# Two head groups per score pass on opposite halves of the array, the stacks of two batches by DMA, and another order of the front: a decoder layer on 8 cores

## The chip, the cores and the metric

One Trainium2 chip, 8 cores. The 32 batches are split four to a core, with no exchange between cores. The metric is the device time in microseconds of the slowest core, lower is better.

## What is computed

A pre-norm decoder layer on x (32, 128, 256): causal self-attention, cross-attention to ctx with a side matrix added to the logits, and a gated feed-forward with ternary weights and rounded activations. All in float32.

```python
# 16 heads of 16; LN is a layer norm without weights
q, k, v = heads(LN(x) @ Wq.T), heads(LN(x) @ Wk.T), heads(LN(x) @ Wv.T)
x = x + softmax(causal(q @ k.T / 4)) @ v @ Wo.T
q2 = (LN(x) @ Wq2.T + bq) / 4
k2 = ctx @ Wk2.T + bk
v2 = k2 @ Wv2.T + bv
x = x + softmax(q2 @ k2.T + side, masked) @ v2 @ Wo2.T + bo
x = x + bitlinear(silu(bitlinear(LN(x), gate)) * bitlinear(LN(x), up), down)
```

## The kernel before

A core has 8 units: self-attention of batches 0 to 3 (u = 0 to 3), then cross-attention of the same (u = 4 to 7). A unit has 16 heads in four groups of four. Scores are exact to about float32 by splitting: q and k are each held as a float16 lead and a float16 rest, and the four slots of 16 rows (lead and rest of q against lead and rest of k) make a contraction of 64 rows. The tile stack holds them: heads 0 to 7 on partitions 0 to 63, heads 8 to 15 on 64 to 127. stack_self is filled by pick_self, 16 matmuls with selection matrices for each batch and each of q and k, and two copies out of PSUM (picked_lead on ACT, picked_rest on DVE). stack_cross gets its keys through DRAM (store_parts, load_stack) and its queries by pick_queries, which is the same 16 matmuls.

Each unit's scores are computed twice. scores(u, g) gives plain scores to one of the two banks s_bank, from which DVE takes the row maxima (row_max). split_max, turn_max on TensorE and maxima on ACT turn the negative maxima into nm_t, 32 rows (16 heads, lead and rest). turned_scores(u, g) gives the transposed scores to one of the two banks st_bank: the mask or the side bias (L456, L458 or L461), minus the maxima by a matmul of 32 rows with head_rows (L464), and the 64-row product (L468). ACT takes the exponential twice (p_hi in float16, p_full in float32), POOL their difference p_lo, and weighted_values multiplies by the values, three matmuls of 17 columns a head.

The order of the work is written out by hand on each engine: a front, then step(t) for t = 0 to 6, then last_steps. step(t) has the turned scores of unit t, the plain scores of unit t + 1, the values and output projection of unit t - 1, and what comes after unit t - 2: the queries of cross-attention (turn_query_rows, cross_queries, pick_queries) or the feed-forward's first products (turn_ffn_rows, gate_up). The engines meet by semaphores. The two batches of a pair share a front: row_stats and normed_rows (DVE), pair_rstd (POOL), turn_rows (TensorE), row_lead (ACT), row_rest (DVE), pair_major (q and k).

The TensorE order of a step before:

```python
turned_scores(t, 0); scores(t + 1, 0); weighted_values(t - 1, 2)
scores(t + 1, 1); turned_scores(t, 1)
# t == 0: pick_self(2, 1); t == 1: pick_self(3, 0); then turn rows
weighted_values(t - 1, 3); scores(t + 1, 2); turned_scores(t, 2)
# cross_queries or gate_up
turn_y(t - 1); weighted_values(t, 0); scores(t + 1, 3); turned_scores(t, 3)
project(t - 1); turn_max(t + 1); pick_queries(t - 2); weighted_values(t, 1)
```

Of the kernel before, what the change touches and what calls it, by code (L numbers as in the profile page):

```python
# [33 lines left out]
P = 128  # L34
# [20 lines left out]
PART_OF_SLOT = {"q": (0, 0, 1, 1), "k": (0, 1, 0, 1)}  # L55
# [17 lines left out]
ROWS_ON_ACT = (1, 2, 3)  # L73
SUMS_STEP = {2: (0, 1), 5: (2,)}
# [39 lines left out]
def build(nc, a):  # L114
    with ExitStack() as ctx:
# [18 lines left out]
        head_bits = sb("head_bits", [2 * H, H * P], U16)  # L134
# [4 lines left out]
        minus_half, eps_col = sb("minus_half", [P, B], F32), sb("eps_col", [P, 1], F32)  # L139
        ones = sb("ones", [P, P], F32)  # L140
        bias_k, bias_k_scaled, bias_v = sb("bias_k", [P, KT], F32), sb("bias_k_scaled", [P, KT], F32), sb("bias_v", [P, D], F32)
# [20 lines left out]
        k_full, v_full, k_split = ctx_t, h, h_split  # L162
# [6 lines left out]
        scratch_k2 = nc.dram_tensor("parts_k2", (2, D, TOK), F16).ap()  # L169

# [7 lines left out]
        nm_t = [sb(f"nm_t{j}", [2 * H, T], BF16) for j in range(2)]  # L178
# [22 lines left out]
        k2_stored, k2_in, out_done = sem("k2_stored"), sem("k2_in"), sem("out_done")  # L201
        pick_ps, pick_act, pick_dve = sem("pick_ps"), sem("pick_act"), sem("pick_dve")
        q2s_ps, q2s_act, q2s_dve = sem("q2s_ps"), sem("q2s_act"), sem("q2s_dve")
        filler_set, const_set, ones_set, bias_scaled, ident_ready = sem("filler_set"), sem("const_set"), sem("ones_set"), sem("bias_scaled"), sem("ident_ready")
# [5 lines left out]
        k2_full, kr_hi, kr_lo, k2_hi, k2_lo = sem("k2_full"), sem("kr_hi"), sem("kr_lo"), sem("k2_hi"), sem("k2_lo")  # L210
# [26 lines left out]
        def picked(name, which, k, b):  # L237

            return stack[name][:, which, k * H4:(k + 1) * H4, b * T:(b + 1) * T]
# [24 lines left out]
        def pick_banks(b, which):  # L264

            if b == 0 and which:
                return bank[2], bank[0]
            if b < 2:
                return bank[2:4] if which else bank[4:6]
            return bank[6:8] if b == 2 else bank[5:7]  # L270
# [12 lines left out]
        def _(sp):  # L283
# [14 lines left out]
            sp.dma_start(w_raw[:, 1, :, :], a[WEIGHTS[1]].rearrange("(k p) n -> p k n", p=P)).then_inc(w_in[WEIGHTS[1]], 16)  # L298
# [7 lines left out]
            sp.dma_start(head_bits[:, :], a["head_bits"]).then_inc(masks_in, 16)  # L306
            sp.dma_start(ctx_t[:, :, :], a["ctx_t"].rearrange("(k p) t -> p k t", p=P)).then_inc(c_in, 16)
            for j in range(3, len(WEIGHTS)):
# [11 lines left out]
            sp.dma_start(bias_q[:, :], a["bq"]).then_inc(misc_in, 16)  # L320
            sp.dma_start(bias_o[:, :], a["bo"].partition_broadcast(P)).then_inc(misc_in, 16)
            sp.dma_start(wo["wo2"][:, :, :], a["wo2"].rearrange("(k p) n -> p k n", p=P)).then_inc(misc_in, 16)
            sp.dma_start(ffn_b[:, :].rearrange("p (k n) -> p k n", n=INNER),
                         a["up"].rearrange("(k p) n -> p k n", p=P)).then_inc(ffn_in["up"], 16)

            sp.wait_ge(w_lo, 4)
            sp.dma_start(ffn_a.rearrange("p (k n) -> p k n", n=INNER),
                         a["gate"].rearrange("(k p) n -> p k n", p=P)).then_inc(ffn_in["gate"], 16)
            sp.wait_ge(k2_lo, KT)
# [18 lines left out]
        def _(pe):  # L348
# [61 lines left out]
            def scores(u, g):  # L410

                out = s_bank[g % 2]
                wait(pe, max_done, u * NG + g - 1)
                if g == 0:
                    wait(pe, mt_ready, u)
                    if is_cross(u):
# [4 lines left out]
                        pe.wait_ge(ident_ready, 1)  # L424
                    else:
                        pe.wait_ge(pick_act, 2 * (u + 1))
                        pe.wait_ge(pick_dve, 2 * (u + 1))
                        if u == 0:
                            pe.wait_ge(masks_in, 48)
                for j in range(HG):  # L430
                    hd = g * HG + j
                    nc.tensor.matmul(out[:, j * T:(j + 1) * T], stack_of(u, 0, hd), stack_of(u, 1, hd), start=(j == 0),  # L432
                                     stop=False, skip_group_check=True)
                if is_cross(u):
                    last = nc.tensor.matmul(out[:, :], ident_r[:, :], over_heads(pos_n[:, u % B, :]),  # L435
                                            start=False, stop=True, skip_group_check=True)
                else:
                    last = nc.tensor.matmul(out[:, :], ident_bf, over_heads(causal[:, 0, :]),  # L438
                                            start=False, stop=True, skip_group_check=True)
                last.then_inc(s_ready, 1)  # L440
# [6 lines left out]
            def turned_scores(u, g):  # L447

                out = st_bank[g % 2]
                wait(pe, exp_done, u * NG + g - 1)  # L450
                if g == 0:
                    pe.wait_ge(mt_ready, u + 1)
                    if is_cross(u):
                        pe.wait_ge(post_lo, 1)
                if is_cross(u):
                    nc.tensor.matmul(out[:, :], ident_r[:, :], over_heads(pos_hi[:, u % B, :]),  # L456
# [143 lines left out]
            def step(t):  # L600
# [18 lines left out]
                if prev:  # L619
                    weighted_values(t - 1, 3)  # L620
# [846 lines left out]
```

## Time and profile before

| | us |
|---|---|
| median of 3 runs | 148.13 (147.57 to 148.71) |
| the profiled execution, whole | 149.82 |
| its slowest core, from first to last instruction | 148.0 |
| TensorE busy on it | 137.5 (93%) |
| DVE, ACT, POOL busy on it | 100.4, 93.5, 75.1 |
| the 128 matmuls of 32 rows (L464), covered time | 12.6 |
| the 256 matmuls of 64 rows (L432, L468), covered time | 25.2 |

Times inside the profile are microseconds from the start of the span. Covered time is the union of overlapping instructions: matmuls are pipelined, so the duration of one is longer than the distance to the next.

### The profile page before, as it was taken

Reading aid. Unit: us, or ns where it says so; the run is one execution under the profiler, and the core shown is the slowest. Engines: PE = TensorE matmul, PEld = TensorE weight load, DVE = VectorE, ACT = ScalarE, POOL = GpSimd, SP = SyncE. Lnnn points to the kernel's source line nnn. Section 1 sums busy time; section 2 is a strip of 40 time slices with the busy share of each in tenths; the row PEclk is TensorE's granted clock in tenths of the full one; section 3 lists DMA queues with packets and bytes.
Section 4 is the critical chain, followed back from the end, with each engine's and each line's share of the span. In section 5 each row is a group of like instructions: output and inputs, shape, how many; then the busy total and the mean of one; then the engine's idle time right before and its main releaser. Section 6 shows DMA issues by size and latency. Waiting matters only on the chain.

```text
span 148.0 us, 3523 instructions; the slowest of 8 cores (144.2 to 148.0 us)
## 1 busy us (share of the span) xinstructions
PE 137.5 (93%) x1393; PEld 96.3 (65%) x1398; DVE 100.4 (68%) x244; ACT 93.5 (63%) x181; POOL 75.1 (51%) x83
## 2 busy tenths in 40 slices
PE   6659999999999999999999999999999999688982
PEld 2237988866666786776776767687666566444651
DVE  2556547865488855479389649527956899989862
ACT  3041555445698677678972687355696486789960
POOL 1143215468558754755748436554334975625330
PEclk9995999999999999999999999999999999999999
DMA  2899898920004980000003500000000000000112
GB/s 90 216 263 268 176 255 231 332 104 0 0 7 142 173 111 4 4 0 2 4 0 113 175 0 0 4 0 0 7 0 0 4 0 0 0 0 4 38 35 71
DMA packets 8800, 10.49 MB, mean 71 GB/s; under 512 B 1328, under 2 KB 7472, under 8 KB 8656
## 3 DMA queue, kind: packets, MB, share of 16 engines
q1 hardware_dynamic: 8368, 9.94, 26.0%
q10 hardware_dynamic: 416, 0.33, 0.8%
q8 instruction: 11, 0.18, 0.5%
q14 instruction: 5, 0.04, 0.1%
HBM read 9.21 MB, written 1.05 MB: 69 GB/s over the span
## 4 chain that ended last, share of the span: by engine, by line
PE 79%; DVE 6%; ACT 5%; DMA 5%; issue 2%; SPq 0%; DVEq 0%; ACTq 0%
PE bank L403 8%; PE bank L468 7%; PE bank L464 7%; PE bank L432 7%; DMA x<-in_x 5%; PE bank L505 5%; PE bank L435 5%; PE bank L374 4%; PE bank L392 4%; PE bank L438 3%; PE bank L456 3%; PE bank L531 3%; PE bank L458 3%; PE bank L461 2%; PE bank L486 2%; PE bank L571 2%
## 5 line engine op out<-in xcount | busy, mean ns | idle before, releaser
L1302 POOL TENSOR_TENSOR p_lo<-p_full,p_hi 128x512 f16<-128x512 f32 x32 | 37.4, 1170 | 34.3 <-ACT p_full L753 34.3
L751 ACT ACTIVATE p_hi<-bank 128x512 f16<-128x512 f32 x32 | 19.1, 597 | 22.6 <-PE bank L468 22.3
L983 DVE TENSOR_REDUCE neg_max<-bank 128x4 f32<-128x512 f32 x32 | 21.6, 686 | 12.5 <-PE bank L435 9.0
L753 ACT ACTIVATE p_full<-bank 128x512 f32<-128x512 f32 x32 | 19.0, 593 | 0.0
L464 PEld LDWEIGHTS bank<-nm_t,head_bits 32*128 32x128 bf16 x128 | 7.1, 93 | 11.3 <-issue 11.3
L464 PE MATMUL bank<-nm_t,head_bits 32*128 32x128 bf16 x128 | 12.6, 217 | 0.0
L351 PE MATMUL bank<-filler 128*128 128x512 bf16 x32 | 10.5, 464 | 1.6 <-DVE filler L1225 1.5
L505 PE MATMUL bank<-wo,yt 128*128 128x256 f32 x32 | 9.0, 404 | 1.0 <-ACT yt L757 1.0
L1347 POOL TENSOR_TENSOR c<-c,gate 128x512 f32<-128x512 f32 x5 | 6.5, 1317 | 5.5 <-DVE gate L1060 5.5
L403 PE MATMUL bank<-q_parts,pick 128*128 128x128 f16 x128 | 8.5, 220 | 0.0
L435 PE MATMUL bank<-pos_n,ident_r 128*128 128x512 f32 x16 | 8.0, 500 | 0.0
L403 PEld LDWEIGHTS bank<-q_parts,pick 128*128 128x128 f16 x128 | 7.3, 98 | 0.8 <-DVE v_self L1221 0.3
L351 PEld LDWEIGHTS bank<-filler 128*128 128x128 bf16 x34 | 3.7, 114 | 5.1 <-issue 2.4
L456 PE MATMUL bank<-pos_hi,ident_r 128*128 128x512 f32 x16 | 6.9, 432 | 0.0
L1217 DVE CAST stack_self<-bank 128x512 f16<-128x512 f32 x8 | 5.5, 685 | 2.1 <-PE bank L403 2.1
L505 PEld LDWEIGHTS bank<-wo,yt 128*128 128x128 f32 x32 | 5.4, 190 | 2.2 <-ACT yt L757 1.2
L807 ACT ACTIVATE tanh<-bank,gate_scale 128x512 f32<-128x512 f32 x8 | 5.5, 690 | 1.6 <-PE bank L571 1.2
L486 PE MATMUL bank<-v_self,p_hi 128*128 128x17 f16 x64 | 6.4, 172 | 0.0
L488 PE MATMUL bank<-v_self,p_lo 128*128 128x17 f16 x64 | 6.4, 171 | 0.0
L487 PE MATMUL bank<-v_self,p_hi 128*128 128x17 f16 x64 | 6.4, 171 | 0.0
L458 PE MATMUL bank<-pos_lo,ident_r 128*128 128x512 f32 x16 | 6.3, 395 | 0.0
L468 PE MATMUL bank<-stack_cross 64*128 64x128 f16 x64 | 6.3, 219 | 0.0
(188 smaller groups left out, 380.9 us busy)
## 6 DMA issues: line engine op xcount, KB each, us to landing
ffn_b<-in_up SPq DMA_DIRECT2D x1, 1024.0 KB, 9.3
w_raw<-in_gate SPq DMA_DIRECT2D x1, 1024.0 KB, 7.9
stack_cross<-parts_k SPq DMA_DIRECT2D x8, 128.0 KB, 5.0
w_raw<-in_down SPq DMA_DIRECT2D x1, 1024.0 KB, 5.6
x<-in_x SPq DMA_DIRECT2D x2, 256.0 KB, 5.7
w_raw<-in_wk SPq DMA_DIRECT2D x2, 256.0 KB, 8.7
pick<-in_pick SPq DMA_DIRECT2D x2, 256.0 KB, 8.3
w_raw<-in_wv SPq DMA_DIRECT2D x2, 256.0 KB, 9.2
```

Of the source, the lines that this page charges most:

```text
L351: nc.tensor.matmul(out[:, :], filler[:, 0:P], filler[:, :], start=True, stop=True, skip_group_check=True)
L403: last = nc.tensor.matmul(banks[k][:, j * T:(j + 1) * T], pick[:, which, j, s, :], src[:, s, k, :], start=(s == 0), stop=(s == 1))
L435: last = nc.tensor.matmul(out[:, :], ident_r[:, :], over_heads(pos_n[:, u % B, :]), start=False, stop=True, skip_group_check=True)
L456: nc.tensor.matmul(out[:, :], ident_r[:, :], over_heads(pos_hi[:, u % B, :]), start=True, stop=False, skip_group_check=True)
L458: nc.tensor.matmul(out[:, :], ident_r[:, :], over_heads(pos_lo[:, u % B, :]), start=False, stop=False, skip_group_check=True)
L464: nc.tensor.matmul(out[:, j * T:(j + 1) * T], head_rows[:, g * HG + j, :], nm_t[u % 2][:, :], start=False, stop=False, skip_group_check=True)
L468: last = nc.tensor.matmul(out[:, j * T:(j + 1) * T], stack_of(u, 1, hd), stack_of(u, 0, hd), start=False, stop=(j == HG - 1), skip_group_c ...
L505: last = nc.tensor.matmul(w_bank[:, D:2 * D], yt[:, k, :], w[:, k, :], start=(k == 0), stop=(k == KT - 1))
L751: nc.scalar.activation(p_hi[:, g * HG:(g + 1) * HG, :], rows, ACT.Exp)
L753: nc.scalar.activation(p_full[g % 2][:, :, :], rows, ACT.Exp).then_inc(exp_done, 1)
L983: nc.vector.tensor_reduce(neg_max[:, g * HG:(g + 1) * HG], s_bank[g % 2][:, :].rearrange("p (h t) -> p h t", t=T), AXX, ALU.max, negate=Tr ...
L1302: nc.gpsimd.tensor_tensor(p_lo[:, g * HG:(g + 1) * HG, :], p_full[g % 2][:, :, :], p_hi[:, g * HG:(g + 1) * HG, :], ALU.subtract).then_inc ...
```

## The change

- The stack of self-attention for batches 2 and 3 comes through DRAM (store_self, load_self) in place of four pick_self with their copies. Which of lead and rest sits in which slot is changed (PART_OF_SLOT), and the order of the weights' columns.
- plain_scores and turned_scores work on two groups at once, one with heads on partitions 0 to 63 and one on 64 to 127 (GROUP_AT = 0, 2, 1, 3), their matmuls taking turns; each waits for both banks to be free. The mask or bias comes first in plain_scores.
- nm_t and head_bits have 128 rows; rows 32 to 127 are set to zero by DVE at the start.
- All first weights are queued on SP, wq1 between the halves of x. The eps addition goes from DVE to POOL, and POOL's weight splits wait for the normed rows. Key pair 0 is ahead of turn_rows(1).
- In step: pick_queries goes ahead of project and turn_max, exps(t, 1) and exps(t, 3) to other places, the key parts of cross-attention are taken from PSUM without the scaled copy k_full, and side_bias, key_masks and others move into steps 0 to 2.

The diff, cut:

```diff
+GROUP_AT = (0, 2, 1, 3)
+ROW_PARTS = ((2 * H, 4 * H), (4 * H, 8 * H))
-        head_bits = sb("head_bits", [2 * H, H * P], U16)
+        head_bits = sb("head_bits", [P, H * P], U16)
-        nm_t = [sb(f"nm_t{j}", [2 * H, T], BF16) for j in range(2)]
+        nm_t = [sb(f"nm_t{j}", [P, T], BF16) for j in range(2)]
+            def store_self(which):
+                n = "qk"[which]
+                for i, s in enumerate(BLOCKS[n]):
+                    sp.dma_start(scratch_1[which][i].rearrange("(p k) t -> p k t", k=KT),
+                                 part[n + "1"][:, s, :, 2 * T:4 * T]).then_inc(self_stored, 16)
+            def load_self(which):
+                for half in range(H2):
+                    for i, first in enumerate(FIRST_BLOCK["qk"[which]]):
+                        base = half * STACK + 2 * i * DH
+                        rows = scratch_1[which][first:first + 2].rearrange("s (d a h) t -> a (s d) h t", a=H2, h=H8)[half]
+                        sp.dma_start(stack["self"][base:base + 2 * DH, which, :, 2 * T:4 * T], rows).then_inc(self_in, 16)
...
+            sp.wait_ge(q_lo, PAIRS)
+            store_self(0)
+            sp.wait_ge(k_lo, PAIRS)
+            store_self(1)
             (wo1, wq2, bq, bo)
+            sp.wait_ge(self_stored, 16 * (len(BLOCKS["q"]) + len(BLOCKS["k"])))
+            load_self(0)
+            load_self(1)
             (wo2, then gate, then up; before: wo2, up, gate)
...
-            def scores(u, g):
+            def plain_scores(u, pair):
+                wait(pe, max_done, u * NG + 2 * pair)
...
+                for out in s_bank:
+                    (mask or bias, start=True)
                 for j in range(HG):
+                    for side, out in enumerate(s_bank):
+                        hd = GROUP_AT[2 * pair + side] * HG + j
+                        ins = nc.tensor.matmul(out[:, j * T:(j + 1) * T], stack_of(u, 0, hd), stack_of(u, 1, hd),
+                                               start=False, stop=(j == HG - 1), skip_group_check=True)
...
-            def turned_scores(u, g):
+            def turned_scores(u, pair):
+                wait(pe, exp_done, u * NG + 2 * pair)
...
+                for side, out in enumerate(st_bank):
+                    (mask or bias)
+                    for j in range(HG):
+                        nc.tensor.matmul(out[:, j * T:(j + 1) * T], head_rows[:, GROUP_AT[2 * pair + side] * HG + j, :],
+                                         nm_t[u % 2][:, :], start=False, stop=False, skip_group_check=True)
                 for j in range(HG):
+                    for side, out in enumerate(st_bank):
+                        (the 64-row product of that side)
...
 step(t) on TensorE:
                 turned_scores(t, 0)
+                plain_scores(t + 1, 0)
                 if prev:
                     weighted_values(t - 1, 2)
+                    weighted_values(t - 1, 3)
                 if t == 0:
+                    width_major("wk2", ctx_split, 5, k2_ps, range(1, KT))
                 (turn_query_rows or turn_ffn_rows)
+                turned_scores(t, 1)
+                plain_scores(t + 1, 1)
                 (cross_queries or gate_up, turn_y(t - 1), weighted_values(t, 0))
+                if is_self(post):
+                    pick_queries(post)
                 if prev:
                     project(t - 1)
                 if t == 0:
+                    keep_clock(w_bank, 4)
                 turn_max(t + 1)
-                if is_self(post):
-                    pick_queries(post)
                 weighted_values(t, 1)
...
 step(t) on ACT: exps(t, 0), exps(t, 1), ..., exps(t, 2), turned_y, query_leads, exps(t, 3), stacked_queries, maxima(t + 1)
 DVE, at the start:
             nc.vector.memset(filler[:, :], 1.0).then_inc(filler_set, 1)
+            for first, end in ROW_PARTS:
+                nc.vector.memset(head_bits[first:end, :], 0).then_inc(rows_set, 1)
+                for j in range(2):
+                    nc.vector.memset(nm_t[j][first:end, :], 0.0).then_inc(rows_set, 1)
```

## Rows read from the trace of the kernel before

**Rows 1.** The page's first line.
```profile
span 148.0 us, 3523 instructions; the slowest of 8 cores (144.2 to 148.0 us)
```
**Rows 2.** Plain self scores (L432) on core 6, then core 7: ns, first and last start.
```profile
L432 PE MATMUL bank<-stack_self x64: 215/217/228, 21.2 to 62.0; 64*128 64x128 f16 x64
...
L432 PE MATMUL bank<-stack_self x64: 216/216/227, 17.3 to 58.1; 64*128 64x128 f16 x64
```
**Rows 3.** The chain in order of time: start, us, what.
```profile
21.22 0.33 PE bank L432 x4
...
31.37 0.33 PE bank L464 x4
...
54.66 0.33 PE bank L464 x4
...
78.04 0.32 PE bank L464 x4
...
84.05 1.09 PE bank L531 x8
...
87.51 1.06 PE bank L505 x4
...
103.59 0.33 PE bank L464 x4
...
115.43 0.33 PE bank L464 x4
```
**Rows 4.** Timeline of TensorE and its weight loads in step 4: start, us.
```profile
77.02 0.17 PE L486 MATMUL bank<-v_self,p_hi 128*128 128x17 f16 x1
...
77.30 0.17 PE L488 MATMUL bank<-v_self,p_lo 128*128 128x17 f16 x1
...
77.64 0.40 PE L458 MATMUL bank<-pos_lo,ident_r 128*128 128x512 f32 x1
77.97 0.39 PE L464 MATMUL bank<-nm_t,head_bits 32*128 32x128 bf16 x4
78.29 0.39 PE L468 MATMUL bank<-stack_cross 64*128 64x128 f16 x4
78.53 0.39 PE L432 MATMUL bank<-stack_cross 64*128 64x128 f16 x4
78.84 0.50 PE L435 MATMUL bank<-pos_n,ident_r 128*128 128x512 f32 x1
...
78.29 0.22 PEld L468 LDWEIGHTS bank<-stack_cross 64*128 64x128 f16 x4
```
**Rows 5.** Timeline of ACT and DVE at the end of step 4.
```profile
85.39 0.37 ACT L757 COPY yt<-bank 128x256 f32<-128x256 f32 x1 [0.22 <-PE bank L496]
85.66 0.63 ACT L770 ACTIVATE q_parts<-bank,bias_q 128x128 f16<-128x128 f32 x2
...
87.04 0.60 DVE L1027 SCALAR_TENSOR_TENSOR q_parts<-bank,bias_q,q_parts 128x128 f16<-128x128 f32 x2
...
87.55 0.60 ACT L751 ACTIVATE p_hi<-bank 128x512 f16<-128x512 f32 x1 [0.22 <-PE bank L468]
...
88.04 0.59 ACT L753 ACTIVATE p_full<-bank 128x512 f32<-128x512 f32 x1
```
**Rows 6.** Timeline of DVE in the front.
```profile
0.92 0.48 DVE L1225 MEMSET filler<- 128x512 bf16 x1 [0.92 <-PEq L1460]
...
1.57 0.11 DVE L1227 MEMSET v_self<- 128x64 f16 x1 [0.17 <-issue]
1.85 0.11 DVE L1228 MEMSET v_self<- 128x64 f16 x1 [0.17 <-issue]
...
4.54 0.75 DVE L1234 BATCH_NORM_STATS2 stats<-x 128x6 f32<-128x256 f32 x2
```
**Rows 7.** Busy us (x instructions) of a stretch of core 6; granted clock third from the end.
```profile
12.00:14.00 2.00, 2.00 (x8) 1.18 (x7) 1.41 (x3) 0.60 (x1) 0.53 (x1) 0.50 0.95 253
```
**Rows 8.** DMA issues: count, KB each, median us from issue to landing.
```profile
stack_cross<-parts_k SPq DMA_DIRECT2D x8, 128.0 KB, 5.0
```

More of the change, by code:

```diff
@@ L463, in turned_scores @@
-                for j in range(HG):
-                    nc.tensor.matmul(out[:, j * T:(j + 1) * T], head_rows[:, g * HG + j, :], nm_t[u % 2][:, :],
-                                     start=False, stop=False, skip_group_check=True)
-                for j in range(HG):
-                    hd = g * HG + j
-                    last = nc.tensor.matmul(out[:, j * T:(j + 1) * T], stack_of(u, 1, hd), stack_of(u, 0, hd),
-                                            start=False, stop=(j == HG - 1), skip_group_check=True)
@@ L472, in weighted_values @@
+                for j in range(HG):
+                    for side, out in enumerate(st_bank):
+                        hd = GROUP_AT[2 * pair + side] * HG + j
+                        ins = nc.tensor.matmul(out[:, j * T:(j + 1) * T], stack_of(u, 1, hd), stack_of(u, 0, hd),
+                                               start=False, stop=(j == HG - 1), skip_group_check=True)
+                        if j == HG - 1:
+                            ins.then_inc(st_ready, 1)
             def weighted_values(u, g):
@@ L618, in step @@
                     turn_ffn_rows(post - B)
-                if prev:
-                    weighted_values(t - 1, 3)
-                scores(t + 1, 2)
-                turned_scores(t, 2)
+                turned_scores(t, 1)
+                plain_scores(t + 1, 1)
                 if is_self(post):
@@ L719, in _ @@
             pick_self(1, 0)
-            scores(0, 3)
+            plain_scores(0, 1)
             pe.wait_ge(pick_act, 2)
@@ L750, in exps @@
                 rows = st_bank[g % 2][:, :].rearrange("p (h t) -> p h t", t=T)
-                nc.scalar.activation(p_hi[:, g * HG:(g + 1) * HG, :], rows, ACT.Exp)
+                first = GROUP_AT[g] * HG
+                nc.scalar.activation(p_hi[:, first:first + HG, :], rows, ACT.Exp)
                 wait(act, pl_done, u * NG + g - 1)
@@ L847, in step @@
                 exps(t, 0)
+                if t == 0:
+                    cross_keys(range(1))
+                exps(t, 1)
                 weight_work(t, 0)
@@ L850, in step @@
                     cross_value_lead(0)
-                exps(t, 1)
                 if is_self(post):
@@ L869, in step @@
                     gate_tanh(post - B, 0)
+                if t == 2:
+                    cross_value_lead(1)
+                exps(t, 3)
                 weight_work(t, 2)
-                exps(t, 3)
-                if t == 1:
-                    picked_lead(3, 1)
-                maxima(t + 1)
                 if is_self(post):
                     stacked_queries(post)
+                maxima(t + 1)
                 if t == 0:
-                    cross_keys(range(KT))
+                    cross_keys(range(1, KT))
                 weight_work(t, 3)
@@ L1146, in step @@
                 if t == 0:
-                    picked_rest(2, 1)
+                    key_masks()
+                if t == 1:
+                    cross_key_parts(range(1))
                 clip_work(t, 1)
@@ L1156, in step @@
                         weight_scale(j, post)
+                if t == 1:
+                    cross_key_parts(range(1, KT))
                 row_max(t + 1, 3)
```

227 lines of the change are left out of this document (94 added, 133 removed).

## The prediction

> **What bounds the kernel now.** I read the page first. Its span line gives the slowest core, 148.0 us, and the fastest, 144.2 [rows 1]; the profiled execution took 149.82 us, so 1.8 us lie outside the span. TensorE is busy 93% of the span (table above), so the question is what its time consists of and how much of it is on the path. Next I compared the cores by the line of the plain scores. Core 6 issues its first score matmul at 21.2 us and core 7 at 17.3 [rows 2]: 148.0 - 21.2 = 126.8 and 144.2 - 17.3 = 126.9. The cores differ in the front alone, and everything behind the first score costs 126.8 us on each. The median of the runs, 148.13, therefore stands for a front of about 148.13 - 1.8 - 126.8 = 19.5 on its slowest core, where the profiled execution had 21.2.
>
> The chain in order of time then cuts the rest into steps; I count each from its first head-row matmul (L464) [rows 3]: from the first score to step 0, 31.37 - 21.22 = 10.15; steps 0 and 1, 23.29; steps 2 and 3, 23.38; steps 4 and 5, 25.55; step 6, 11.84; what follows 115.43 is the feed-forward tail. From 31 to 124 us that chain is TensorE nearly throughout.
>
> Last, the timeline of TensorE inside one cross score group [rows 4] shows what such a group is made of. Four L464 matmuls lie in 0.39 us with one matmul of 0.21 at the end: they start (0.39 - 0.22)/3 = 58 ns apart, and so do the 64-row ones of L468 and L432. The last of L464 starts at 77.97 + 0.17 = 78.14 and L468 at 78.29: 0.15 instead of 0.06. From L458, which streams 0.21, to L464 it is 0.33 instead of 0.21. From the last of L432 (78.53 + 0.17 = 78.70) to L435 it is 0.14. L468 to L432, both of 64 rows, costs nothing extra (78.46 to 78.53). So a change of the number of rows costs 0.08 to 0.12 us, and a group that stays at one number runs at 58 ns. The step itself is a queue on TensorE: DVE, ACT and POOL wait for it, not it for them.
>
> **The change, part by part.**
>
> Head rows with 128 rows. The 128 matmuls of L464 ran at 58 ns and will at 128 rows too, so they gain nothing themselves; the switch 32 to 64 rows goes. With two groups per switch, a unit has 2 entries into 64-row mode on each side instead of 4, and its mask or bias matmul now comes ahead of the scores.
>
> Scores on alternate halves. The trace of before shows no two matmuls on different halves side by side. One bound is no gain, 58 ns each (L468); the other is two streams at a time, 29 ns. Loads and issue allow that: the twelve matmuls of 17 columns start from 77.02 to 77.30, (0.28/11) = 25.5 ns apart, each with its own load [rows 4]. I take 29, because that row shows every part of the path but the stream going at 25.5, and because the two sides write to different banks. A pair of groups is then: turned, cross: 2 x (0.23 + 0.23 + 4 x 0.058) + 0.10 + 0.23 = 1.71 us; turned, self: 2 x (0.21 + 0.23) + 0.10 + 0.23 = 1.22; plain, self 0.76, plain, cross 1.0 (0.14 for the entry and the exposed load of L435, 2 x 0.23, 0.10, 0.23). At 58 ns each pair is 0.23 longer. Before, one cross unit had 4 x (0.23 + 0.33 + 0.32 + 0.32) + 4 x (0.32 + 0.34) = 7.4 us of this; after, 5.4.
>
> The Trainium skill (TensorE: Matmul & The Clock Gate, Part 3) says that a weight load overlaps a running matmul only where its rows are others. By that rule the same-half groups of now would expose their loads and alternation would win more than I count. The rows of L468 speak against it here: its four loads, all for one half, lie in 0.22 us while its matmuls run 58 ns apart [rows 4], so loads overlap within a half too and the gain I count is the stream's alone.
>
> What the pairs cost in waits. A turned pair may not start before ACT has read both banks of the pair before it. Two groups are four activations; one starts 0.49 after the other (87.55 to 88.04) and the last takes 0.59 [rows 5]: 0.1 + 3 x 0.49 + 0.59 = 2.2 us after the end of the pair. TensorE has in that time the plain pair (1.0), weighted_values twice (0.62) and turn rows (0.3): 1.9, so the first half of a step waits some 0.3.
>
> The second half of a step with cross queries (2 to 5) goes worse, since pick_queries is moved ahead of project and turn_max. From the end of the second turned pair: plain pair 1.0, cross_queries 1.09 [rows 3], turn_y 0.3, so ACT copies y from 2.45 on. In the trace L757 starts at 85.39, the query leads at 85.66, and end at 86.29: 0.9 us [rows 5], to 3.35. The rests take 0.60 on DVE (L1027), to 4.0. TensorE has only weighted_values (0.31) under that, to 2.7: it stands for 1.3 to 1.5 us. Behind it in its queue stand project (1.06, L505), turn_max and weighted_values(t, 1), and ACT's maxima for the next turned pair: 4.05 + 0.95 (16 matmuls at 58 ns) + 1.06 = 6.1, and 0.6 more from turn_max over ACT's copy to the next pair (an estimate: 0.17 for the matmul as L486, and a copy of no more than the 0.37 of L757), 6.7. Before, this work stood under scores(3) and turned_scores(3). So a cross step is 1.71 + 2.25 + 1.71 + 6.7 = 12.37 us, and with the three sums 0.5 longer.
>
> By step, before against after. Steps 4 and 5: 12.37 + 12.87 = 25.25 for 25.55. Steps 2 and 3: with self pairs at first, 11.84 + 11.4, and 0.25 for the longer bias at step 4's head: 23.5 for 23.38. Step 6 has gate_up in place of the queries: 1.71 + 2.5 (ffn_rows of DVE is late) + 1.71 + 5.1 = 11.0 for 11.84. Step 1 loses its two pick_self (32 matmuls at 58 ns with their entries, 1.9) but waits for maxima 2 and 3 behind the second part of cross_key_parts, 1.22 + 2.25 + 1.22 + 8.1 = 12.8, and step 0 waits for exps(0, 1) behind cross_keys, 1.22 + 3.4 + 1.22 + 3.7 = 9.55: together 22.35 for 23.29. From the first score to step 0: plain pairs 1.5, values 3.0, two picks 1.9, fillers 0.43, turn_max, keys 1.5: 8.7 for 10.15. The last steps 0.2 shorter. Sum: -0.3 + 0.1 - 0.8 - 0.95 - 1.45 - 0.2 = -3.6, call it **-3.5 us** behind the first score.
>
> The stack by DMA. Its eight loads are like those of stack_cross, 5.0 us in the median from issue to landing [rows 8]. The last key rest is at about 24 us; stores, the four transfers queued before the loads, and the loads land at 37 to 39, and plain_scores(2, 0) asks for them at about 42. Cover 3 us; cost nothing. SP waits for q_lo and k_lo with wo1, wq2 and the feed-forward weights behind it; the first is asked for at 47, gate at 45, up at 51; gate would land at 42. If the cover fails, each us late is a us on the path.
>
> The front. DVE now fills head_bits (2 x 2048 two-byte zeros a row) and nm_t four times ahead of row_stats(0). The nearest rows are the fills of 512 and 64 elements, which start their followers 0.65 and 0.28 us later: 0.84 ns an element [rows 6]. At 2048 elements a fill is 1.94 us; as 1024 words of four bytes, which zeros allow, 1.08. I take the latter, and 4 x 0.28 for nm_t: 3.3 us; the upper end is 5.2. Row statistics then start at 6.2 instead of 4.54 (the wait for ident hid 1.6 of it), on every core alike. The eps addition on POOL adds 0.1. Walking the chain with the durations of core 0: transposes 9.3, first wq1 product 10.6 (no wait for wq any more, as it is queued ahead of x's second half), wq1 done 12.2, wk1 13.6, turn_rows(1) 14.55 (behind query_rest and the second root), pick 15.9, and from there 4.0 us as now: first score at 20.0. TensorE stands 2 to 3 us before the transposes. On core 6 shorter gaps ended in a granted clock of 0.50 between 12 and 14 us [rows 7], which doubles durations; I add 0.6, half of what a drop would cost: **20.6 for 21.2, -0.6 us**.
>
> The Trainium skill (VectorE: DVE Perf Modes, Zero memsets can be issued as uint32) says that a fill takes a cycle per element and that zeros of two bytes can be issued as half as many words. By it the fills are 2 x 1.07 us, an estimate; no row here shows a zero fill of this kind.
>
> Small moves: key parts without the scaled copy, one scaling less on DVE, side_bias into step 0, weight_lead(4) earlier: all under TensorE's queue, whose work is unchanged; nothing, and up to 0.3 if one is late.
>
> Sum against the profiled execution: 149.82 - 3.5 - 0.6 = 145.7; I predict **145.8 us**, 1.6% under the median of 148.13. (A front of 20.6 is over the 19.5 that the median stands for, so of the 3.5 us behind the front 1.1 is given back there.)
>
> **Rivals.**
> (a) The halves do not run side by side. Place: the two score loops. Each pair is 0.23 longer, and of the pairs 25 are on the path (three per step and four outside): +5.75, **151.5 us**. It ends faster than before only if the mean distance is under 29 + 29 x (2.3/5.75) = 41 ns. For it: no row shows it. Against: the 25.5 ns.
> (b) The fills run at 2048 elements, or the clock stays at its lower level for the whole front. +1.9 for the fills and 1.0 for the clock: **148.7 us**.
> (c) The waits that I put before pick_queries and behind ACT are shorter than my walk, and TensorE stays the bound as now. Four waits of 1.4, of which other chains keep half, and some 0.5 in the steps 0 and 1: **142.5 us**. For it: before, TensorE's queue absorbed everything. Against: rows 5 give the chain of 1.9 us with only 0.6 under it.
>
> **How the numbers follow.** Forecast 0.48, (a) 0.20, (b) 0.20, (c) 0.12. The forecast's own range is 144.5 to 147.1. 1% (1.5 us) is about what can be told from no change here. Below 146.65 lie three quarters of the forecast, (c) and a little of (b): 0.50. Above 149.6 lie (a) and a third of (b): 0.26. Within, 0.24. The range reaches from (c) to (a), 142.5 to 151.5.
>
> **What would show it.** Starts of the 64-row matmuls 29 ns apart on the mean; TensorE idle for 1 to 1.5 us ahead of pick_queries in steps 2 to 5, where before there was none, and its busy share down; ACT's exps(t, 3) behind the query leads; the first fill of head_bits about 1 us long and bn_stats at about 6.2; first score on all cores within half a us of one another, near 20.6; plain_scores(2, 0) not waiting for a DMA. It would be wrong if the 64-row starts are 58 ns apart, if the stack lands after 42 us, or if the front's clock falls for more than 3 us.

## The result, and the profile after

| | before | after |
|---|---|---|
| time, median of 4 runs | 148.33 us (147.57 to 148.71) | 152.71 us (152.38 to 153.49) |
| profiled execution / slowest core's span | 149.82 / 148.0 | 152.66 / 150.7 |
| TensorE busy | 93% | 84% |
| first score | 17.3 to 21.2 us [rows 2] | 19.5 us on every core |

The ratio is 1.029, with a 95% interval of 1.021 to 1.036: the change makes the kernel slower, and the prediction (145.8 us, range 142.5 to 151.5) missed it and had the wrong sign. (In some executions of any kernel the cores of one half of the chip ran at a clearly lower clock throughout; the ratios leave these out.) The page of the kernel after (it is that of core 4), its span line, TensorE's busy time, the slices of TensorE with the granted clock, and one of the costliest groups; the span line answers to [rows 1]:

```profile
span 150.5 us, 3413 instructions; the slowest of 8 cores (147.7 to 150.7 us)
...
PE 126.7 (84%) x1337; PEld 86.2 (57%) x1337; DVE 101.4 (67%) x244; ACT 89.4 (59%) x177; POOL 73.3 (49%) x83
...
PE   6678999976995999789869969996998989688982
...
PEclk9999999999699569999999999999999999999999
...
L430 PE MATMUL bank<-q_parts,pick 128*128 128x128 f16 x96 | 6.4, 220 | 5.5 <-DVE q_parts L1037 5.5
```

TensorE is busy 10.8 us less than before (126.7 for 137.5), and the span is longer. On cores whose clock did not fall during their work, before core 7 and after core 5, it is 136.9 and 123.2 us: 13.7 us less, since matmuls at the lower clock count as longer. Two things stand in the time's place: idle time ahead of pick_queries (L430), and digits of 5 and 6 in the row of the clock. The list by cores shows what the second is worth:

```profile
core 0: 150.7 us, clock 0.964
...
core 5: 147.7 us, clock 0.994
core 6: 150.7 us, clock 0.965
```

All cores have their first score at 19.5 us, so the 3.0 us between them arise behind it, and they go with the clock. (The span of core 5 hides a part: its last output is issued at 144.2 us and lands 3.2 us later, where core 2's takes 1.7. Its work ends 4.3 us ahead of core 0's.) The waits of TensorE on core 5 (us in total, times, longest):

```profile
PE bank L430 <- DVE q_parts L1037: 5.5, 4, 1.4
PE bank L472 <- DVE nm L1001: 3.2, 3, 1.4
PE bank L385 <- DVE h L1258: 2.1, 2, 1.4
PE bank L493 <- ACT p_full L768: 1.8, 3, 0.9
```

Before, no wait of TensorE behind the first score was longer than 1.0 us, on the same core.

The steps, each counted from its first head-row matmul as in [rows 3], on a core without a fall of the clock in it (before core 7, after core 5), and on core 0 of after ("predicted" is the forecast's sum for the step):

| us | before | predicted | after, core 5 | after, core 0 |
|---|---|---|---|---|
| first score to step 0 | 10.15 | 8.7 | 8.92 | 8.93 |
| step 0 | 9.69 | 9.55 | 10.37 | 10.37 |
| step 1 | 13.59 | 12.8 | 12.52 | 13.89 |
| step 2 | 11.46 | 11.84 | 11.83 | 13.33 |
| step 3 | 11.92 | 11.65 | 12.66 | 14.04 |
| step 4 | 12.55 | 12.37 | 12.72 | 12.72 |
| step 5 | 13.00 | 12.87 | 13.17 | 13.17 |
| step 6 | 11.84 | 11.0 | 11.10 | 11.10 |

(Step 3's predicted 11.65 is the 11.4 with the 0.25 for the longer bias.) Core 0 loses 1.4 to 1.5 us in each of steps 1, 2 and 3 and is otherwise equal to core 5 up to step 6. So does core 6; cores 3 and 4 lose 4.0 us in step 1 (two falls, the first behind the wait of 1.42 us at the end of step 0, the second twice as long), core 1 2.0 in steps 1 and 3 together, cores 2 and 7 1.4 in step 3, and core 5 nothing. The waits are the same on all of them, and those of 1.35 us in steps 4 and 5 had no fall behind them on any core. Stretches of core 0, and then of core 5, at the end of step 1 (busy us and instructions of TensorE, its loads, DVE, ACT, POOL; the granted clock is third from the end, as in [rows 7]):

```profile
core 0 of [0, 1, 2, 3, 4, 5, 6, 7], span 150.7 us
...
46.00:48.00 2.00, 0.67 (x7) 0.21 (x6) 1.93 (x5) 0.20 (x2) 1.15 (x1) 0.95 0.68 225
48.00:51.00 3.00, 3.00 (x25) 3.00 (x25) 0.99 (x4) 3.00 (x6) 0.91 (x2) 0.50 0.35 96
...
core 5 of [0, 1, 2, 3, 4, 5, 6, 7], span 147.7 us
...
48.00:51.00 3.00, 3.00 (x36) 3.00 (x33) 1.68 (x5) 3.00 (x6) 0.91 (x2) 1.00 0.60 125
```

From 46 to 48 us both cores stand in the same wait, busy 0.67 of 2 us. Then core 0's clock is at 0.50, the lower level (1.2 GHz), for 3 us, in which it has 25 matmuls where core 5 has 36.

A long wait is not the only thing that a fall can follow. The kernel before had one behind its first score too, on core 5, which no sentence of the forecast uses: step 2 takes 12.88 us there for 11.46 on the others. TensorE has no idle time at all on that core from 40 to 62 us:

```profile
core 5 of [0, 1, 2, 3, 4, 5, 6, 7], span 146.8 us
...
54.00:56.00 2.00, 2.00 (x29) 1.39 (x28) 1.05 (x3) 1.25 (x4) 0.92 (x1) 1.00 0.03 4
...
57.50:60.90 3.40, 3.40 (x29) 3.11 (x29) 0.66 (x6) 1.58 (x5) 1.61 (x2) 0.50 0.02 5
```

Whether the halves run side by side is seen in TensorE's timeline of step 4 on core 5, which answers to [rows 4]:

```profile
76.88 0.40 PE L501 MATMUL bank<-stack_cross 64*128 64x128 f16 x8
...
77.88 0.40 PE L465 MATMUL bank<-stack_cross 64*128 64x128 f16 x8
...
83.42 0.38 PE L530 MATMUL bank<-ident,y 128*128 128x128 f32 x2
...
85.43 1.07 PE L430 MATMUL bank<-q_parts,pick 128*128 128x128 f16 x16 [1.35 <-DVE q_parts L1037]
86.33 1.08 PE L539 MATMUL bank<-wo,yt 128*128 128x256 f32 x4
```

Eight score matmuls lie in 0.40 us, where [rows 4] have four in 0.39: (0.40 - 0.22)/7 = 26 ns apart. They do. The mean hides how: by the starts of the single matmuls they come in twos, 3 or 4 ns apart, and the next two follow 53 to 63 ns behind, so that each half goes at the old pace. And here is the new wait with the chain that ends it, turn_y (L530) at 83.42, and on ACT and DVE (this answers to [rows 5]):

```profile
83.83 0.37 ACT L772 COPY yt<-bank 128x256 f32<-128x256 f32 x1 [1.22 <-PE bank L530]
84.10 0.63 ACT L785 ACTIVATE q_parts<-bank,bias_q 128x128 f16<-128x128 f32 x2
...
84.77 0.61 DVE L1037 SCALAR_TENSOR_TENSOR q_parts<-bank,bias_q,q_parts 128x128 f16<-128x128 f32 x2 [0.55 <-ACT q_parts L785]
```

The front, DVE's fills and first statistics, and TensorE's transposes behind them (this answers to [rows 6]):

```profile
1.67 0.91 DVE L1238 MEMSET head_bits<- 32x1024 uint32 x1 [0.27 <-issue]
...
3.00 0.91 DVE L1238 MEMSET head_bits<- 64x1024 uint32 x1 [0.27 <-issue]
...
5.20 0.69 DVE L1249 BATCH_NORM_STATS2 stats<-x 128x6 f32<-128x256 f32 x2
...
8.23 0.63 PE L385 MATMUL bank<-ident,h 128*128 128x128 f32 x4 [1.36 <-DVE h L1258]
```

So three questions are open: is it the wait or the clock that costs; is the wait one of order alone; and what did the pairs and the 128 rows gain, if the total shows nothing of it.

### The profile page after: what moved, and what is told of

It reads as the page before. It is cut to its first block and busy times, and to the rows that moved or that the text cites. A ratio compares the mean times of both kernels' runs of the same rounds, so it can differ in the third digit from the quotient of the medians.

```text
span 150.5 us, 3413 instructions; the slowest of 8 cores (147.7 to 150.7 us)
## 1 busy us (share of the span) xinstructions
PE 126.7 (84%) x1337; PEld 86.2 (57%) x1337; DVE 101.4 (67%) x244; ACT 89.4 (59%) x177; POOL 73.3 (49%) x83
## 5 line engine op out<-in xcount | busy, mean ns | idle before, releaser
L768 ACT ACTIVATE p_full<-bank 128x512 f32<-128x512 f32 x32 | 19.4, 607 | 0.0
L496 PE MATMUL bank<-nm_t,head_bits 128*128 128x128 bf16 x128 | 13.1, 227 | 0.0
L496 PEld LDWEIGHTS bank<-nm_t,head_bits 128*128 128x128 bf16 x128 | 9.0, 102 | 6.8 <-issue 5.2
L430 PE MATMUL bank<-q_parts,pick 128*128 128x128 f16 x96 | 6.4, 220 | 5.5 <-DVE q_parts L1037 5.5
L430 PEld LDWEIGHTS bank<-q_parts,pick 128*128 128x128 f16 x96 | 5.5, 98 | 5.9 <-DVE q_parts L1037 5.9
L493 PE MATMUL bank<-causal_bits,ident_bits 128*128 128x512 bf16 x16 | 6.8, 428 | 1.5 <-ACT p_full L768 1.2
L772 ACT COPY yt<-bank 128x256 f32<-128x256 f32 x8 | 3.0, 378 | 7.5 <-PE bank L530 7.5
L760 ACT COPY nm_t<-bank 32x128 bf16<-32x128 bf16 x8 | 2.0, 253 | 8.4 <-PE bank L472 8.4
L1318 POOL TENSOR_TENSOR row_ve<-row_mv,eps_col 128x1 f32<-128x1 f32 x8 | 2.1, 266 | 9.6 <-DVE row_mv L1024 9.6
L1070 DVE SCALAR_TENSOR_TENSOR gate<-tanh,bank 128x512 f32<-128x512 f32 x8 | 5.5, 686 | 1.0 <-ACT tanh L822 0.9
L520 PE MATMUL bank<-v_self,p_hi 128*128 128x17 f16 x64 | 6.1, 173 | 0.0
```

The lines of the kernel that those rows point to most:

```text
L430: last = nc.tensor.matmul(banks[k][:, j * T:(j + 1) * T], pick[:, which, j, s, :], src[:, s, k, :], start=(s == 0), stop=(s == 1))
L493: nc.tensor.matmul(out[:, :], ident_bf, over_heads(causal[:, 1, :]), start=True, stop=False, skip_group_check=True)
L496: nc.tensor.matmul(out[:, j * T:(j + 1) * T], head_rows[:, GROUP_AT[2 * pair + side] * HG + j, :], nm_t[u % 2][:, :], start=False, stop=Fa ...
L768: nc.scalar.activation(p_full[g % 2][:, :, :], rows, ACT.Exp).then_inc(exp_done, 1)
L1070: link(dve, nc.vector.scalar_tensor_tensor(out=gate[j][:, :], in0=tanh[j][:, :], scalar=1.0, in1=g[:, :], op0=ALU.add, op1=ALU.mult), g_do ...
```

## The experiments

The times of the kernel before beside the three groups of experiments were 149.09, 148.93 and 149.29 us; times are medians.

**The waits filled, e1_fill.** In the changed kernel:

```
+ def keep_half(out, count):   # into the free columns of y_bank
+     for _ in range(count):
+         nc.tensor.matmul(out[:, H * VW:512], filler[:, 0:P], filler[:, 0:512 - H * VW], start=True, stop=True, ...)
  in step(t), ahead of turned_scores(t, 1):
+     t == 0: keep_clock(y_bank, 4)      t == 1: keep_clock(w_bank, 2)
  ahead of pick_queries(post):
+     keep_half(y_bank, 12)
  ahead of turn_max(t + 1):
-     t == 0: keep_clock(w_bank, 4)
+     t == 0: keep_clock(w_bank, 10)     t == 1: keep_half(y_bank, 12)
```

> The changed kernel with dummy matmuls in TensorE's waits: four of 512 columns ahead of the second turned pair of step 0 (wait 0.92 us), six more ahead of turn_max in step 0 (1.42), twelve of 240 columns ahead of turn_max in step 1 (1.33) and ahead of pick_queries in steps 2 to 5 (1.35 to 1.44). No wait gets shorter. Theory (the waits make the granted clock fall, and each fall costs about 1.4 us on top of the wait): the clock stays near 1.00 up to 120 us on all cores, the cores that had three falls lose 3 to 4 us, 148.3 to 149.5 us. Rival (the waits alone are the cost, the clock is a symptom): 152.5 or more. Rival (dummy matmuls delay the real ones): over 153.

148.37 us (148.31 to 148.44 in ten runs); to the kernel before 0.997 (0.993 to 1.001). This is inside the expected 148.3 to 149.5. The cores and the stretches of core 0 that were slow, the first as above, the others in steps 2 and 3:

```profile
core 0: 146.5 us, clock 1.000
...
core 6: 146.5 us, clock 0.998
...
48.00:51.00 3.00, 3.00 (x35) 3.00 (x35) 1.69 (x6) 3.00 (x6) 0.91 (x2) 1.00 0.22 58
61.50:65.20 3.70, 3.54 (x41) 2.17 (x42) 2.28 (x5) 2.29 (x5) 2.44 (x4) 1.00 0.02 7
75.50:79.00 3.50, 3.50 (x55) 2.27 (x55) 3.43 (x7) 1.64 (x4) 2.51 (x4) 1.00 0.20 36
```

The steps of core 5 keep their lengths to 0.02 us, and the slowest core is 4.2 us shorter. So 4.3 us of the time (152.71 - 148.37) are the clock. In all ten executions no core has a clock under 0.997, while in ten of the thirteen of the kernel before beside them at least one core is under 0.99. So dummy matmuls in the waits keep the clock up; that the waits alone set the falls off is not shown, as the fall on core 5 of before has none ahead of it. The other side of it: with the clock up, the part behind the first score takes 126.9 us (146.4 - 19.5), and in the kernel before 126.9 (144.2 - 17.3 on core 7). What the change gained behind the first score was lost there again, most of it in the waits themselves.

**project ahead of pick_queries, e2_project_first and e9_project_first_fill.**

```
-                if is_self(post):
-                    pick_queries(post)
                 if prev:
                     project(t - 1)
+                if is_self(post):
+                    pick_queries(post)
```

> The changed kernel with project(t - 1) issued ahead of pick_queries in steps 2 to 5, nothing else. Theory (the wait for q_parts is a matter of TensorE's order: turn_y, the copy on ScalarE, query_leads, query_rests take 2 us and only weighted_values lies behind them): the wait of 1.35 us falls to about 0.3, 1.0 us in each of four steps, and with it some of the falls of the clock: 152.7 - 4.2 - 1.4 to 2.8 = 145.7 to 147.1 us. Rival (VectorE or ScalarE is the bound there, so the wait comes back at turn_max or at the next step's first pair): within 1 us of 152.7.

The four times scatter: 146.66, 149.09, 149.09 and 155.9 us, in the last with cores 4 to 7 at a clock of 0.83 to 0.87. In the profiled execution (146.66, in the expected range) two cores without a fall had a span of 143.1 and 143.2 us, the six with one fall in step 1 143.9 to 144.9. So the edit was run again with dummy matmuls in steps 0 and 1:

> The kernel of e2_project_first (project ahead of pick_queries) with the dummy matmuls of e1_fill in steps 0 and 1 only, so that the clock stays up. Theory: order and clock are two costs that add: against e1_fill (148.37 us) only the wait ahead of pick_queries goes, 0.9 to 1.0 us in each of four steps, 144.5 to 145.2 us, with the clock at 1.00 on all cores. Rival (with the waits of 1.35 us merely filled, the order does not matter, another chain ends the step): 148.

145.17 us (145.08 to 145.21; expected 144.5 to 145.2), clock 1.00 on all cores, to the kernel before 0.974 (0.968 to 0.981). Steps 2 to 5 take 10.94, 11.81, 12.18 and 12.26 us for 11.84, 12.65, 12.72 and 13.18 of e1_fill: 3.2 us together, as the medians (148.37 - 145.17 = 3.2). The end of step 4, timeline of TensorE on core 5:

```profile
82.60 1.13 PE L543 MATMUL bank<-wo,yt 128*128 128x256 f32 x4 [0.17 <-ACT yt L782]
83.78 1.07 PE L434 MATMUL bank<-q_parts,pick 128*128 128x128 f16 x16
84.78 0.23 PE L476 MATMUL bank<-ident_bits,nm 128*32 128x128 bf16 x1
85.76 0.47 PE L492 MATMUL bank<-pos_hi,ident_r 128*128 128x512 f32 x1 [0.37 <-issue]
```

The wait of 1.35 is gone. 0.37 comes back ahead of the next step (L492), because ACT copies the stacked queries (from 84.95 for 0.61 us) ahead of the maxima, which turn_max had ready at 85.0. Order and clock are two costs: 3.2 us with the clock held up, and 4.3 with the order left as it was. They are not independent. In e2's best execution the order alone took 6.05 us off (152.71 to 146.66), as its cores had at most one fall for three; in its two of 149.09 us one core still had a clock of 0.965 and a span of 147.3.

**What alternation does, e3_in_turn and e5_same_half.** The first issues the eight matmuls of a pair group by group, the second puts both groups on one half (it starts from e1_fill, so that the clock stays out of it):

```
 e3   -for j in range(HG):
      -    for side, out in enumerate(s_bank):
      +for side, out in enumerate(s_bank):
      +    for j in range(HG):            (and so for st_bank)
 e5   -GROUP_AT = (0, 2, 1, 3)
      +GROUP_AT = (0, 1, 2, 3)
```

> The changed kernel with the 8 score matmuls of a pair issued group by group (four on one half of the rows, then four on the other) in place of alternating halves; banks, waits and the rest of the order are as they are. If alternating halves is what makes 8 matmuls take the time of 4, each run of 8 takes 0.63 us for 0.40: 32 runs, 7.4 us of TensorE's work, of which the parts ahead of a wait are hidden: 156 to 160 us. Rival (the pairs gain nothing, the 29 ns a matmul come from elsewhere): 152.7.

> The kernel of e1_fill (148.37 us, clock at 1.00) with one tuple changed: both head groups of a pair lie on the same half of the rows (groups 0 and 1, then 2 and 3), all else equal. Theory (two matmuls of 64 rows run side by side only when they stand on different halves, whatever the order inside the run of 8, as e3_in_turn showed 0.41 us for it): each run of 8 takes 0.63 us for 0.40, 32 runs, and with the dummy matmuls TensorE has hardly a wait left that could hide it: 148.4 + 6 to 7.4 = 154.4 to 155.8 us. Rival (the 29 ns have to do with the two banks or with the mask issued first, not with the halves): 148.4.

e3 took 153.73 us, with 152.50 the lowest of five; its ratio to the kernel before, 1.028 (1.018 to 1.039), is that of the changed kernel. The expectation of 156 to 160 us missed, and on core 7 of e3 the steps without a fall are within 0.03 us of the changed kernel's. e5 took 153.40 us (153.38 to 153.44), 5.0 more than e1_fill and 1.0 under the expected range. TensorE at the start of step 0 on core 5, e3 first:

```profile
29.26 0.41 PE L501 MATMUL bank<-stack_self 64*128 64x128 f16 x8
29.60 0.60 PE L460 MATMUL bank<-causal_bits,ident_bits 128*128 128x512 bf16 x2
```

and e5:

```profile
29.65 0.62 PE L505 MATMUL bank<-stack_self 64*128 64x128 f16 x8
30.20 0.60 PE L464 MATMUL bank<-causal_bits,ident_bits 128*128 128x512 bf16 x2
```

From the run of eight to the mask behind it: 0.34 us in e3, 0.33 in the changed kernel (29.18 to 29.51), 0.55 in e5. It is the half that counts, not the order: four matmuls for one half and then four for the other still run side by side. In e3 the starts come in twos as well, 13 ns apart. Only the last matmul of each group signals a semaphore, and these two are the last two to start (29.435 and 29.448 us): so the fifth in the program, the first of the other half, starts ahead of the second. On one half they are (0.62 - 0.22)/7 = 57 ns apart. 32 runs by 0.22 are 7.0 us; 5.0 are seen. Step 3, which waits for y, does not change (12.67 for 12.65), steps 1, 2 and 4 to 6 grow by 0.55 to 0.61 us of the 0.88 that four runs would make, and step 0 by 1.4, more than its four runs; the cause of that is open.

**The rows of the maxima, e7_rows32, and the fills, e6_fills_late.** Both start from e1_fill.

```
 e7   -head_rows[:, GROUP_AT[...] * HG + j, :], nm_t[u % 2][:, :]
      +head_rows[0:2 * H, GROUP_AT[...] * HG + j, :], nm_t[u % 2][0:2 * H, :]     (no zero-fills)
 e6    picked_rest(0, 0)
      +zero_rows(*ROW_PARTS[0])
       query_rest(1)
       picked_rest(0, 1)
      +zero_rows(*ROW_PARTS[1])           (none ahead of row_stats(0))
```

> The kernel of e1_fill with the maxima's matmuls on 32 rows, as in the kernel before, and no zero-fills. Theory (going from 128 rows to 32 and back costs about 0.1 us each way, by the starts in the kernel before: 0.32 and 0.33 us ahead of and behind the four matmuls for 0.23 and 0.22): 32 groups by 0.15 to 0.2 is 5 to 6.4 us, less 1.0 for the front: 152.2 to 153.8 us. Rival (the number of rows does not matter to the time): 147.4.

> The kernel of e1_fill with the zero-fills of head_bits and nm_t moved on VectorE from ahead of the row statistics to behind picked_rest(0, 0) and picked_rest(0, 1), where VectorE has idle time of 1.3 and 1.1 us. Theory (the fills hold up the first statistics from 4.16 to 5.20 us, and the front with them): the first score at 18.5 for 19.5, 147.3 to 147.6 us. Rival (x and wq1 on one queue are what is late, the fills are hidden): first score 19.5, 148.4.

e7 152.30 us (expected 152.2 to 153.8), e6 148.02 (expected 147.3 to 147.6, missed). TensorE in step 4 of e7, core 5, where a group is L491, L493 and four L499 of 32 rows:

```profile
76.39 0.40 PE L493 MATMUL bank<-pos_lo,ident_r 128*128 128x512 f32 x1
76.72 0.39 PE L499 MATMUL bank<-nm_t,head_bits 32*128 32x128 bf16 x4
77.05 0.50 PE L491 MATMUL bank<-pos_hi,ident_r 128*128 128x512 f32 x1
```

From the start of L493 to that of the four it is 0.33 us, and from there to the matmul behind them (L491) 0.33; in e1_fill, at the same place with 128 rows, 0.24 (75.62 to 75.86) and 0.21 (to 76.07). Against e6, which also has no fills in the front, the 32 rows cost 4.3 us. The fills cost only 0.35 (148.37 to 148.02): on core 3 of e6 the statistics start at 4.00 us and the first score is at 18.4, but on core 5 they wait for x until 4.97 and the first score is at 19.4, and the slowest core sets the time. Of the 1.0 us that I expected of the fills a third was there.

**The stack by DMA, e4_no_stack_dma.** store_self and load_self left out, units 2 and 3 read the stacks of 0 and 1.

> The changed kernel without the five stores and eight loads that stack batches 2 and 3; the scores of batches 2 and 3 read the stacks of batches 0 and 1, so that part of the output is left wrong. Nothing waits for self_in. Theory (the DMA stack is hidden): within 0.7 us of 152.7. Rival (its traffic holds up the weights behind it on the queue, or the engines' reads): 1.5 us or more below.

153.71 us, lowest 153.03, 0.3 over the expected range: nothing is gained without the transfers. What is longer are cores with other falls (a clock down to 0.960, two with a fall in step 5); core 2, without one up to step 4, takes 10.37, 12.52, 11.84, 12.66 and 12.73 us for steps 0 to 4, the changed kernel's own lengths. In the changed kernel the last of the eight is issued at 28.9 us and they take 6.4 from issue to landing, so the last lands at about 35; plain_scores(2, 0) starts at 39.9.

**Waits taken out by order, e8_best**, and two variants of it.

```
 TensorE, step(t)                         ScalarE, step(t)
  project(t - 1)                           exps(t, 0)
 +t < 2: weighted_values(t, 1)            -t == 0: cross_keys(range(1))
  t == 0: keep_clock(w_bank, 8)            exps(t, 1)
 +t == 1: token_major("wv2", ..., 0, 1)   +t == 0: cross_keys(range(1))
  turn_max(t + 1)                          ...
 +pick_queries(post)                      +maxima(t + 1)
  t >= 2: weighted_values(t, 1)            stacked_queries(post)
  t == 1: token_major("wv2", ..., 2, 3)   -maxima(t + 1)
 (TensorE's pick_queries ahead of project goes)
 VectorE: fills as in e6, normed_rows(1) ahead of query_rest(0)
 GpSimd: pair_rstd(1) ahead of split_weight(1)
```

> The changed kernel with the waits taken out by order: project and turn_max ahead of pick_queries (on ScalarE maxima ahead of stacked_queries); in step 0 cross_keys of the first tile behind the second exps, weighted_values(0, 1) ahead of turn_max and 8 dummy matmuls there; in step 1 weighted_values(1, 1) and half of wv2's products ahead of turn_max; the zero-fills late as in e6_fills_late; the second rstd ahead of the split of wk1. By the cores of e2_project_first whose clock did not fall (span 143.1), less 0.9 + 1.2 in steps 0 and 1 and 1.0 to 1.7 in the front: span 139.5 to 141, 141.3 to 142.8 us, faster than both kernels. If the clock still falls once: 1.2 to 1.4 more. Rival (a chain through ScalarE and VectorE is the bound): 144 to 145.

141.55 us (141.14 to 142.09); to the kernel before 0.952 (0.946 to 0.958). Its page:

```profile
span 140.3 us, 3421 instructions; the slowest of 8 cores (138.9 to 140.3 us)
...
PE 123.8 (88%) x1341; PEld 83.8 (60%) x1341; DVE 103.2 (74%) x244; ACT 88.8 (63%) x177; POOL 73.3 (52%) x83
```

On core 5 the first score is at 17.8 us, the steps 0 to 6 take 9.29, 11.21, 11.31, 11.49, 11.84, 12.30 and 11.10. TensorE no longer waits for queries, at most 0.5 us for maxima and 0.7 for exponentials, and the clock is 0.998 or more on every core with only four dummy matmuls added.

> The kernel of e8_best (141.55 us) with wq1 issued from ScalarE's queue again, as in the kernel before. In the changed kernel wq1 takes 4.0 us from issue to landing on SyncE's queue, before 5.6 us on ScalarE's; x 4.6 for 5.0. Theory (the front waits for x and its statistics, wq1 is cast 3 us ahead of its use): within 0.5 us of 141.55. Rival (one queue is worth its 1.6 us, or x lands earlier without wq1 behind it): 1 us or more away, to either side.

141.78 us (ratio to before 0.954, 0.946 to 0.962): the one queue is worth nothing that can be measured.

> The kernel of e8_best with both groups of a pair on the same half, as in e5_same_half. There the halves were worth 5.0 us (153.40 for 148.37). Theory (in a kernel with hardly a wait the 32 runs at 0.22 us more each stand in full): 141.55 + 5.5 to 7.1 = 147.0 to 148.7 us, which is the kernel before. Rival (part of it falls into waits that a slower run of scores shortens): under 146.

Four runs gave 146.86, 150.72, 151.27 and 151.38 us; in the last three one core has a clock of 0.953 or 0.954 (148.9 us in the profiled one), and 146.86 is 5.3 over e8_best. The seven other cores of the profiled run span 143.8 to 144.8 us, where e8_best has 138.9 to 140.3. On core 5 the part behind the first score is 126.3 us (144.8 - 18.5) for 121.1 (138.9 - 17.8): the halves are worth 5.2 us, as in e5, and the expectation of 5.5 to 7.1 was too high. Step 3 hides its share here too (11.50 for 11.49).

## Why the prediction was wrong, step by step

Its parts against what was measured: 145.8, less 1.1 for the front (19.5 for 20.6), plus 3.6 behind the first score at full clock (146.4 - 19.5 = 126.9 in e1_fill for 123.3), plus 4.3 for the clock (150.7 - 19.5 = 131.2): 152.6 for 152.7.

- **The reading under the forecast: "The cores differ in the front alone, and everything behind the first score costs 126.8 us on each".** It was read from cores 6 and 7. Core 5 of the same trace has its first score at 18.4 us and a span of 146.8: 128.4, for the fall of the clock in its step 2. With that row the clock behind the first score could not have been put at nothing.
- **The step that failed, first: "it stands for 1.3 to 1.5 us".** The wait was forecast in its place and size (1.35 in steps 3 to 5, 1.44 in step 2) and priced at its own length. I asked about the granted clock only in the front, where [rows 7] showed a fall, and in no rival behind the first score: the term was nothing, without a reason. Behind a wait of 1.3 to 1.4 us the clock was at 0.50 for some 3 us, 1.4 to 1.5 us for each time on core 0. That came three times there, 4.3 us. e1_fill shows that it is the clock; e9, that the wait costs its own length besides.
- **"-3.5 us behind the first score": measured 0 at full clock.** The gains are real and larger than that: 5.0 for the halves (e5), 4.3 for staying at 128 rows (e7 against e6), and the picks of batches 2 and 3. The rest went into waits. The pieces that I sized too small: a turned cross pair takes 1.97 us (L492 at 75.31 to L461 at 77.28 in e1_fill) for 1.71. I took 0.23 for each bias matmul where the one that follows matmuls of another kind takes 0.31. That is 0.26 twice in each of steps 4 and 5, of which 0.35 and 0.30 are left over the forecast. (The plain cross pair, written out, is 0.93 and not the 1.0 that the sum used; the trace has 0.99, so the 1.0 was luck.) Step 0 was 0.8 over: turn_max waits 1.42 us, and the instruction ahead of it on DVE, shown below, takes 1.01 us where it takes 0.17 in step 4. Step 3 was 1.0 over, 0.73 of it a wait of turn_y for y, behind two halves of t_gate on DVE that take 1.56 and 1.26. The last steps took 33.5 us for 32.7 before, 0.8 more instead of 0.2 less: waits of 0.51 for exps, 0.50 for f_round and 0.22 for hq_t, which the order of before had covered.
- **"I take 29" ns for the two halves: right.** Two start together and the next two 53 to 63 ns later. Rival (a) was wrong. e5 shows what it would have cost, 5.0 us, near its 5.75. e3 shows that alternating was not needed for it.
- **The front, 20.6 us: 19.5.** The fills were 0.87 us apart from their followers rather than 1.08, nm_t's 0.2 rather than 0.28, and the clock did not fall there. The statistics start at 5.20 for my 6.2. The form of the fill was right: by the Trainium skill (VectorE: DVE Perf Modes, Zero memsets can be issued as uint32) it is a word a cycle. By the page's clock that is 1.07 us for 1024, an estimate; the trace has 0.91 us, a little quicker. Rival (b) had a clock that stays low, in the wrong place.
- **The DMA stack at nothing: right** (e4, landing 5 us ahead of its use).
- **Rival (c), the waits shorter, 142.5 us:** not so in this kernel; e8_best shows that it takes an order that I had before me. Before, pick_queries stood behind project and turn_max. My own walk gave 1.4 us of idle time in four steps, and I named the cause, pick_queries moved ahead of project, but entered it among what the pairs cost. It was the price of a line moved: e9 gives 3.2 us back without touching a pair.
- **"A queue on TensorE: DVE, ACT and POOL wait for it, not it for them"** was true of before and ended with the change: 13.7 us less work in larger lumps, with the same chains through ACT and DVE between them.

```profile
36.64 0.17 DVE L999 CAST nm<-neg_max 128x16 bf16<-128x16 f32 x1
36.85 1.01 DVE L1001 TENSOR_TENSOR nm<-neg_max,nm 128x16 bf16<-128x16 f32 x1
```

These are DVE's last two instructions ahead of turn_max in step 0 of the changed kernel, core 5. L1001 takes 0.17 us in step 4 and 1.01 here, while GpSimd works on rests (35.54 to 37.8). What makes it long was not tried.

## What to carry to other kernels

Work taken off the bound engine is gained only where something else is ready to be put there: after grouping small steps into larger ones, walk the chain that each next step waits for, and put independent matmuls (here project, half of wv2's products, a group of weighted values) into the hole before blaming the grouping. Price an idle stretch of TensorE by what the granted clock does behind it, not by its length; compare cores of one run, since those with and without a fall show the price directly. And run the changed kernel once with the holes filled by dummy matmuls: what that gives back is the clock, and what is left is order and work.

## What the runs showed of the hardware

- **A wait of 1.33 to 1.44 us could cost its own length again.** At equal waits some cores kept their clock and some did not: cores 0, 3, 4 and 6 lost some 4.0 to 4.3 us in steps 1 to 3 (150.5 to 150.7 us), core 1 2.0 (148.3), cores 2 and 7 1.4 and core 5 none (all three 147.7, core 5 for its late last output). With the waits filled no core had a clock under 0.997 in ten executions (e1_fill). A fall needs no wait, though: core 5 of before had one with TensorE busy throughout, 1.4 us.
- **Matmuls of 64 rows on different halves run side by side whether issued in alternation or four and four** (0.33 and 0.34 us for eight), and on one half they take 0.55. Two on different halves start 3 or 4 ns apart in alternation, and 13 ns where the program has them four places apart. The Trainium skill (TensorE: Matmul & The Clock Gate, Part 1) says that the distance of two starts never falls below about 25 ns however few the columns. The trace of this case does not agree for different halves: 25 to 26 ns is only the mean of a run of eight.
- **A change of the number of rows costs about 0.1 us each way**: 0.33 and 0.33 us from the bias matmul to four matmuls of 32 rows and from these to the next, 0.24 and 0.21 with four of 128. Filling 96 rows with zeros was worth 4.3 us in 32 such groups, and took 2.7 us of DVE's time (1.67 to 4.34).
- **The same DVE instruction took 0.17 or 1.01 us** (L1001), and the first operation on t_gate (L1129) 0.68 in step 4 and 1.56 in step 3. The long ones ran beside work of GpSimd, but so did the 0.68 (76.33, with L1320 and L1340 on GpSimd from 76.19). The cause was not tried.
